# The attention core of a second transformer layer, moved from VectorE and GpSimd to TensorE

**Trace summary.** How to read it: one execution, slowest core, us unless ns; L and a number is a source line. 1 busy time by engine, 2 the same in 40 slices (tenths; PEclk the granted TensorE clock), 3 DMA queues, 4 the chain that set the end, 5 groups by cost and what they waited for, 6 DMA issues and landing times.

```text
span 547.7 us, 9536 instructions
## 1 busy us (share of the span) xinstructions
PE 425.0 (78%) x2728; PEld 272.9 (50%) x2729; DVE 342.2 (62%) x817; ACT 178.9 (33%) x415; POOL 142.3 (26%) x149
## 2 busy tenths in 40 slices
PE   3978889228998399999999985688578777776695
PEld 3633357115665166666666654444333445444463
DVE  5567938305656066665653325766766799999935
ACT  2232320004444144444345541112133444444310
POOL 2237000100000000000000007600460567677664
PEclk9997889659999599999999998567788999999998
DMA  8973775651114311111111115480121134333364
GB/s 286 435 315 135 148 165 132 122 118 41 40 38 107 62 41 38 38 54 49 38 42 59 49 40 182 134 384 1 58 98 38 48 97 114 96 105 96 78 185 141
DMA packets 53813, 60.91 MB, mean 111 GB/s; under 512 B 21505, under 2 KB 49538, under 8 KB 53026
## 3 DMA queue, kind: packets, MB, share of 16 engines
q1 hardware_dynamic: 49577, 51.26, 31.7%
q0 software_dynamic: 3072, 8.39, 4.5%
q10 hardware_dynamic: 1136, 0.92, 0.7%
HBM read 39.51 MB, written 20.84 MB: 110 GB/s over the span
## 4 chain that ended last, share of the span: by engine, by line
PE 43%; DVE 15%; DMA 13%; issue 11%; POOL 7%; SPq 6%; ACT 3%; DVEq 1%; ACTq 1%; POOLq 0%
PE ps L1339 7%; PE ps L1354 6%; PE ps L1262 6%; POOL stack L560 5%; PE ps L1439 4%; DMA k_parts<-xg 4%; DMA xg<-xg_scratch 4%; PE ps L1422 4%; DVE dots L1205 3%; SPq L418 3%; PE ps L1421 3%; DVE big L1199 3%; DMA xnb<-nmT 2%; PE ps L1388 2%; PE ps L1390 2%
## 5 line engine op out<-in xcount | busy, mean ns | idle before, releaser
L560 POOL DMA_INDIRECT stack<-yg_scratch,slot x32 | 31.0, 969 | 240.3 <-DMA yg_scratch<-yb 231.5
L1339 PE MATMUL ps<-wreg,xgT 128*128 x256 | 81.3, 441 | 0.6 <-ACT xgT L806 0.6
L959 DVE COPY xgT<-ps 128x256 f32<-128x256 f32 x32 | 13.6, 424 | 87.3 <-PE ps L1339 86.3
L1354 PE MATMUL ps<-wreg,hT 88*128 (+1 forms) x192 | 56.0, 400 | 3.3 <-issue 2.2
L1339 PEld LDWEIGHTS ps<-wreg,xgT 128*128 128x128 f32 x256 | 44.6, 194 | 11.5 <-issue 1.8
L587 POOL TENSOR_TENSOR big<-wreg 128x384 f32 (+1 forms) x32 | 37.1, 1160 | 43.5 <-DVE dots L1205 27.0
L553 POOL DMA_INDIRECT xg_scratch<-xnb,slot x32 | 32.9, 1028 | 53.0 <-DVE slot L915 43.8
L1332 PE MATMUL ps<-const,xg 128*128 128x128 f32 x128 | 25.7, 283 | 22.2 <-issue 18.4
L1346 PE MATMUL ps<-const,hh 128*88 128x128 f32 (+1 forms) x96 | 22.7, 290 | 24.5 <-DVE hh L970 24.3
L1288 PE MATMUL ps<-xnb,front 128*128 128x512 f32 (+1 forms) x80 | 39.6, 647 | 2.5 <-DVE wreg L947 2.5
L1024 DVE TENSOR_REDUCE nm<-ps 128x1024 f32 (+1 forms) x32 | 38.9, 1216 | 0.3 <-PE ps L1395 0.3
(11 more groups left out here) (187 smaller groups left out, 822.7 us busy)
## 6 DMA issues: line engine op xcount, KB each, us to landing
xg<-xg_scratch SPq DMA_DIRECT2D x64, 128.0 KB, 2.1
yg_scratch<-yb SPq DMA_DIRECT2D x64, 128.0 KB, 1.7
wreg<-in_w_in SPq DMA_DIRECT2D x1, 5632.0 KB
xg_scratch<-yb SPq DMA_DIRECT2D x1, 4096.0 KB, 19.1
wreg<-in_w_in SPq DMA_DIRECT2D x1, 4096.0 KB, 12.5
wreg<-in_w_out SPq DMA_DIRECT2D x1, 2816.0 KB
stack<-q_parts SPq DMA_DIRECT2D x6, 384.0 KB
wreg<-in_w_out SPq DMA_DIRECT2D x1, 2048.0 KB, 18.3
```

Source lines behind the costliest of these rows:

```text
L560: nc.gpsimd.indirect_dma_start(out=results[:, i, k, :], out_offset=None, in_=yg_dram[l], in_offset=bass.IndirectOffsetOnAxis(ap=slot[l][:, ...
L1339: last = mm(bank(1, 2 * width), xgT[:, c, :], w_in[l][:, bass.ds(e, 1), c, :].rearrange("p e n -> p (e n)"), start=c == 0, stop=c == DC - 1)
L1354: last = mm(bank(3, D), hT[0:kp, k, :], w_out[l][:, bass.ds(e, 1), k, :].rearrange("p e n -> p (e n)"), start=k == 0, stop=k == kc - 1)
```

**Old kernel.**

| what | value |
|---|---|
| device time, median of 3 (lowest to highest) | 550.84 us (547.35 to 552.52) |
| profiled execution, first to last instruction | span 547.7 us, 9536 instructions |
| busy: PE / DVE / ACT / POOL | 425.0 / 342.2 / 178.9 / 142.3 us |
| expert loop of layer 2, window 428 to 518 us: PE / DVE / ACT / POOL busy | 64.61 / 86.89 / 39.86 / 61.80 us |
| the same window: granted TensorE clock, DMA share | 1.00, 0.34 |
| before the loop, 395 to 428 us: PE / DVE / ACT / POOL busy | 25.73 / 21.82 / 11.41 / 12.80 us |
| behind the loop, 518 to 548 us: PE / DVE / ACT / POOL busy | 22.84 / 15.52 / 3.61 / 16.66 us |

**Reference program.**

```python
q = q * cos + _rotate_half(q) * sin
k = k * cos + _rotate_half(k) * sin
k = jnp.repeat(k, rep, axis=1)          # 8 heads to 16
v = jnp.repeat(v, rep, axis=1)
# _softmax_kernel: x / |x|, p = x @ R.T (8 values), [sin p, cos p] / sqrt(16)
qp = _softmax_kernel(q, rand_matrix)
kp = _softmax_kernel(k, rand_matrix)
kv = jnp.einsum('bhsf,bhsd->bsfd', kp, v)
out = jnp.einsum('bhsf,bsfd->bhsd', qp, kv)
out = out.reshape(b, s, HID)
return out @ Wo.T + bo
```

**Change tried.** The features are made batch by batch (four batches of 256 tokens) in transposed layout, 16 features on the partitions. ScalarE stores them to HBM, and GpSimd loads them back as `side`, where each of four groups of 16 partitions holds a quarter of a batch's tokens for all heads. Sine and cosine come from one activation, each with a bias and bounds of its own, so the angles exist twice. The values go to HBM and come back as `vals`, with zeros outside the blocks. The loop keeps only the experts' work. Behind it, in four rounds, TensorE makes the dots of all pairs of heads in products of 16 rows by 32 columns by 64 (`pairs`), VectorE multiplies them by a 0/1 mask that keeps pairs of the same batch (`products`), TensorE multiplies by the values (`mixed`), and ScalarE copies the result in the projection's layout. The shared expert's second product, the projection and the bias are then summed in one bank for each tile (`finished`). The store and reload of the attention, and the transposes of it, go away.

```diff
+SIDE = 4
+GROUPS = S // SIDE
+ROUNDS = 4
+PAIR = SIDE * G1
...
+        side = wreg[:, tail:tail + B * QKH1 * GROUPS].rearrange("p (h b t) -> p h b t", b=B, h=QKH1)
+        prod = wreg[:, tail + B * QKH1 * GROUPS:tail + B * QKH1 * GROUPS + ROUNDS * S]
+        assert tail + B * QKH1 * GROUPS + ROUNDS * S <= E * (IN0 + OUT0)
+        vals = xnb[:, 0:GROUPS * GROUPS].rearrange("p (s q n) -> p s q n", s=H1, q=SIDE)
+        raw = [prod[:, 0:NC1 * S], rotT0[:, 0:NC1 * S]]
+        turns = rt.rearrange("p k n -> p (k n)")
+        attnT = big[:, 0:DC * T].rearrange("p (c b h s) -> p c b h s", c=DC, b=B, h=H1)
...
+        def shared_banks(l, u):
+            return (2 * (u % 2), 2 * (u % 2) + 1) if l == 0 else ((6, 7), (3, 5))[u % 2]
...
-            def store_attention(i):
-                sp.wait_ge(core_done, i * RING[1] + RING[1])
-                sp.dma_start(attn1_dram.rearrange("h (i p) d -> i p h d", p=P)[bass.ds(i, 1), :, :, :].rearrange("i p h d -> (i p) h d"),
-                             xn[:, bass.ds(i, 1), :].rearrange("p i (h d) -> p (i h) d", h=H1)).then_inc(attn_stored, 16)
...
-            def products(j, r, turn):
-                if later(j, 2):
-                    pool.wait_ge(dots_done, j - 1)
-                pool.wait_ge(feat_ready, 2)
-                q, k, _ = core_parts(turn, r)
-                nc.gpsimd.tensor_tensor(prod_k[r % 2][:, 0:POOL_K], q[:, 0:POOL_K], k[:, 0:POOL_K], ALU.mult).then_inc(prod_k_ready, 1)
-                if later(j, 2):
-                    products_v(*core_before(j, r, turn))
-            def products_v(_, r, turn):
-                pool.wait_ge(qkv_ready[1], NT)
-                d, v = dots_and_values(turn, r)
-                nc.gpsimd.tensor_tensor(prod_v[r % 2][:, 0:POOL_V], d[:, 0:POOL_V], v[:, 0:POOL_V], ALU.mult).then_inc(prod_v_ready, 1)
             ring = RING[1]
-            for j in range(ring + 1):
-                products(j, j % ring, j // ring)
-            steps(pool, products, ring + 1, NBLK)
-            for j in range(NBLK - 2, NBLK):
-                pool.wait_ge(dots_done, j + 1)
-                products_v(j, j % ring, j // ring)
-            pool.wait_ge(prod_v_ready, NBLK)
-            pool.wait_ge(own_v, NBLK)
+            pool.wait_ge(sh_up[1], 2 * len(SCH1))
+            pool.wait_ge(scattered[1], 16 * TOP * NT)
+            nc.gpsimd.memset(vals, 0.0).then_inc(vals_zeroed, 1)
+            for b in range(B):
+                pool.wait_ge(feat_stored[b], 16 * TPB)
+                for q in range(SIDE):
+                    nc.gpsimd.dma_start(side[q * 32:q * 32 + HD1, :, b, :],
+                                        f_dram[:, :, b * S + q * GROUPS:b * S + (q + 1) * GROUPS].rearrange("h f t -> f h t")).then_inc(side_in, 16)
+            pool.wait_ge(vals_zeroed, 1)
+            pool.wait_ge(vals_stored, 16)
+            for ga in range(SIDE):
+                for b in range(B):
+                    nc.gpsimd.dma_start(vals[ga * PAIR + b:(ga + 1) * PAIR:B, :, :, ga * HD1:(ga + 1) * HD1].rearrange("p s q n -> p (s q) n"),
+                                        v_dram[b * S:(b + 1) * S, :].rearrange("(n ga) (g d) -> ga g n d", ga=SIDE, g=G1)[ga]).then_inc(vals_in, 16)
             for r in range(ring):
...
+            def features(b):
+                act.wait_ge(args_ready, b + 1)
+                activate(feat(b), by_tile(raw[b % 2]), ACT.Sin, bias=const[:, C_BIAS:C_BIAS + 1]).then_inc(feat_ready, 1)
+                act.wait_ge(feat_ready, b + 1)
+                for t in range(TPB):
+                    at = (b * TPB + t) * P
+                    act.dma_start(f_dram[:, :, at:at + P].rearrange("(c h) f t -> (h f) c t", c=NC1), feat(b)[:, t, :, :]).then_inc(feat_stored[b], 16)
...
+            squared(SIDE)
+            for b in range(2):
+                turned_out(2 * b)
+                turned_out(2 * b + 1)
+                squared(SIDE + 1 + b)
+                angles_out(b)
+            squared(NT - 1)
+            shared(1, SCH1, [0, 1])
+            features(0)
+            features(1)
+            for b in range(2, B):
+                turned_out(2 * b)
+                turned_out(2 * b + 1)
+                angles_out(b)
+            features(2)
             shared(1, SCH1, [2, 3])
+            features(3)
...
+            def mixed_out(k):
+                act.wait_ge(mixed_done, k + 1)
+                dst = big[:, 0:DC * T].rearrange("p (c n r k) -> p k c r n", c=DC, r=SIDE, k=ROUNDS)[:, k]
+                activate(dst, bank(6 + k % 2).rearrange("p (c r n) -> p c r n", c=DC, r=SIDE), ACT.Copy, scale=2.0 / HD1).then_inc(attnT_ready, 1)
+            for k in range(ROUNDS):
+                mixed_out(k)
...
+            def args(b):
+                dve.wait_ge(angle_ready, b + 1)
+                raw_ = raw[b % 2]
+                done.add(V.tensor_scalar(turns, raw_, float(1 / TWO_PI), const[:, C_TURN:C_TURN + 1], ALU.mult, ALU.add))
+                done.settle()
+                done.add(V.tensor_scalar(turns, turns, ROUND, None, ALU.add))
+                done.settle()
+                done.add(V.tensor_scalar(turns, turns, ROUND, None, ALU.subtract))
+                done.settle()
+                done.add(V.scalar_tensor_tensor(raw_, turns, -TURN_HI, raw_, ALU.mult, ALU.add))
+                done.settle()
+                done.add(V.scalar_tensor_tensor(raw_, turns, -TURN_LO, raw_, ALU.mult, ALU.add))
+                done.settle()
+                V.tensor_scalar(raw_, raw_, const[:, C_LOW:C_LOW + 1], const[:, C_HIGH:C_HIGH + 1], ALU.max, ALU.min).then_inc(args_ready, 1)
+                dve.wait_ge(args_ready, b + 1)
...
+            unit(0)
+            for i in range(SIDE, NT):
                 rotate(i)
-            done.settle()
-            done.add(V.tensor_scalar(ss[:], ss[:], 1e-12, None, ALU.max))
-            done.settle()
-            done.add(V.tensor_scalar(rnorm[:].bitcast(I32), ss[:].bitcast(I32), 1, None, ALU.logical_shift_right))
-            done.settle()
-            done.add(V.tensor_scalar(rnorm[:].bitcast(I32), rnorm[:].bitcast(I32), -1.0, RSQRT_GUESS, ALU.mult, ALU.add))
-            for _ in range(RSQRT_STEPS):
-                done.settle()
-                done.add(V.tensor_tensor(rsq[:], rnorm[:], rnorm[:], ALU.mult))
-                done.settle()
-                done.add(V.scalar_tensor_tensor(rsq[:], rsq[:], -0.5, ss[:], ALU.mult, ALU.mult))
-                done.settle()
-                done.add(V.scalar_tensor_tensor(rnorm[:], rsq[:], 1.5, rnorm[:], ALU.add, ALU.mult))
-            done.settle()
-            shared(1, SCH1, [0])
-            dve.wait_ge(angle_ready, NT)
-            by_head = angle.rearrange("p (n f) -> p n f", f=FE1)
-            done.add(V.tensor_tensor(by_head, by_head, rnorm[:, :, :].rearrange("p i h -> p (i h)").unsqueeze(2)
-                                     .broadcast_to([P, NS, FE1]), ALU.mult))
-            done.settle()
-            half_turn = 3.1415925
-            done.add(V.tensor_scalar(turns, angle, float(1 / TWO_PI), ROUND, ALU.mult, ALU.add))
-            done.settle()
-            done.add(V.tensor_scalar(turns, turns, ROUND, None, ALU.subtract))
-            done.settle()
-            done.add(V.scalar_tensor_tensor(reduced, turns, -TURN_HI, angle, ALU.mult, ALU.add))
-            done.settle()
-            done.add(V.scalar_tensor_tensor(reduced, turns, -TURN_LO, reduced, ALU.mult, ALU.add))
-            done.settle()
-            V.tensor_scalar(reduced, reduced, -half_turn, half_turn, ALU.max, ALU.min).then_inc(args_ready, 1)
-            shared(1, SCH1, [1])
-            dve.wait_ge(sine_ready, 2)
-            V.tensor_scalar(feat[:, :, :, FE1:HD1].rearrange("p i h f -> p (i h) f"), turns.rearrange("p (n f) -> p n f", f=FE1),
-                            -2.0, 1.0, ALU.mult, ALU.add).then_inc(feat_ready, 1)
+            unit(1)
+            shared(1, SCH1, [0, 1])
+            for b in range(3):
+                args(b)
             shared(1, SCH1, [2, 3])
-            dve.wait_ge(feat_ready, 2)
-            def own_dots(j, r, turn):
-                if later(j, 2):
-                    dve.wait_ge(dots_done, j - 1)
-                q, k, _ = core_parts(turn, r)
-                V.tensor_tensor(prod_k[r % 2][:, POOL_K:], q[:, POOL_K:], k[:, POOL_K:], ALU.mult).then_inc(own_k, 1)
-            def own_values(j, r, turn):
-                dve.wait_ge(dots_done, j + 1)
-                if later(j, 2):
-                    dve.wait_ge(core_done, j - 1)
-                d, v = dots_and_values(turn, r)
-                V.tensor_tensor(prod_v[r % 2][:, POOL_V:], d[:, POOL_V:], v[:, POOL_V:], ALU.mult).then_inc(own_v, 1)
-            def sum_dots(j, r):
-                dve.wait_ge(own_k, j + 1)
-                dve.wait_ge(prod_k_ready, j + 1)
-                V.tensor_reduce(dots[:, r, :].rearrange("p (h g) -> p h g", h=HPS), prod_k[r % 2], AX.X, ALU.add).then_inc(dots_done, 1)
-            def sum_values(j, r, turn):
```

(168 more changed lines are left out.)

201 lines of the change are left out of this document (69 added, 132 removed).

**Outcome.** The kernel now needs 6.0% more time.

The kernel after takes 583.4 us (579.29 to 586.86), the kernel before 549.78 us. The ratio is 1.060, with a 95% interval of 1.052 to 1.068: slower. The profiled execution is the fastest of its four, 579.29 us. Some executions of the kernel before were disturbed and are slower; the ratios here leave these out, the medians do not.

What follows compares the result with a forecast made beforehand. The prediction took VectorE to bound the second layer's expert loop before the change and TensorE to set its step after. Its terms were 550.8 - 24 + 6 + 23 = 556 us, with a range of 539 to 580 us.

Steps and rivals of the forecast that it cites:

- The loop 24 us shorter: Second layer's expert loop: VectorE keeps only gating, TensorE sets the step; 32 steps at 0.74 us less save 24 us.
- The loop starts 6 us later: Ahead of the loop: angles reduced over both feature halves, last batch's sines before ScalarE's first gate; start 6 us later.
- 23 us more behind the loop: Behind the loop: TensorE's own chain of 51 us (rounds 28, sums 18, rest some 5), 23 us more than before.
- GpSimd's 32 DMAs open the range upwards: In the shorter loop: GpSimd also issues 32 small-piece DMAs; if late, pairs and gathers wait; no size given.

**Why the prediction was wrong.**

**The main cause of the measured outcome** is the new chain behind the loop, as the prediction said: 55.8 us instead of 28.6 us. With its four rounds left out (pairs, mask, second product, copy) the stretch took 29.3 us, the gathers set the end again, and the kernel took 556.6 us instead of 583.4. Before the change, TensorE's work behind the loop ran under the gathers. In the kernel after the last gather is issued at 545.5 us, but TensorE works until 573.9 us, so the end waits for TensorE. The late start of the loop (+18.5 us) and the faster loop (-14.6 us) nearly cancel. The prediction had the direction right, but at 556 us, with a range up to 580, it fell short of 583.4: it took 12.5 us too little for the late start, 9.4 us too much for the faster loop and 4.2 us too little for the chain behind it.

**"The loop 24 us shorter", as VectorE no longer sets its step**: the mechanism was right. The steps went from 2.89 to 2.0 to 2.15 us apart, since VectorE keeps only the gate. The term was mis-sized: 14.6 us. Some 5 us went to late blocks: with the rounds left out the loop took 76.1 us, with GpSimd's 32 loads left out too 71.1 us, and the block loads early in the loop landed in 2.1 us instead of 5.4. Another 2 us went to the first two steps, 3.10 and 3.31 us at a clock of 0.50, which ran after TensorE had been idle for 8.42 us; where it had been idle for 0.56 us only, they took 2.01 and 2.43 us at full clock.

The Trainium skill, DMA: Bandwidth & Descriptors, section Specifications, asks for transfers of at least 512 B for full rate; these loads have pieces of 256 B and 64 B. The trace is in line with it, as 96 KB and even 32 KB took a median of 5.8 us to land, and the engines were full at 146 GB/s, where they moved 430 GB/s elsewhere in the same kernel. But no run here varies the size of the pieces alone, and with the loads held back the waits for late blocks stood beside the 96 KB loads in pieces of 256 B only, none beside the 32 KB loads in pieces of 64 B; so the piece size alone does not decide it.

**"The loop starts 6 us later"**: this is the step that failed most. It was 18.5 us, counted from the first gather of the first layer's results. The prediction counted the doubled angle work and one sine, and nothing for waits between the engines. But each engine keeps the order of its program: copies that TensorE needed stood behind sines that waited for VectorE (12.72 us idle), and the last batch's angles stood behind the shared expert's gates. Moving ScalarE's copies forward brought the loop 9.9 us closer to the shared expert's first product, and moving the last batch ahead of the gates another 6.2 us (the kernel took 578.8 us with the first move and 575.1 us with both). Together these are 16.0 us, with all of the angle work still done. Of these, 2.1 us are one VectorE operation that had waited beside GpSimd's memset. What is left of the 18.5 us is 2.5 us, or 7.1 us if the 107.0 us of the kernel with both moves, from the first gather to the loop, are held against the 99.9 before the change (its stretch ahead of the shared expert's products took 75.0 us at a clock of 0.73, against 70.4 us at 0.81 in the kernel after). Either way it is the smaller part; no run halves the angle work, so what of this rest the doubling costs is not shown.

**"23 us more behind the loop", for four rounds and eight tiles of sums**: 27.2 us. Its parts erred both ways. A round of pairs was priced at 4.6 us and took 3.13 to 3.40, 25 to 27 ns an instruction instead of 36; whether the 16 separate parts of the array do this is not shown, as the products that gave the 36 ns also move 128 columns instead of 64. The second product was priced at 1.2 us a round and took 2.3 to 2.6. The four rounds were priced at 28 us and took 27.9 (13.1, 5.0 for the mask, 9.8), which is luck: the pairs fell 5.3 us below their price and the second product rose 5.0 us above its own. The miss is in the sums, priced at 18 us, which took 22.3. That was a slip in the multiplication: eight tiles of ten instructions, at four in 1.13 us, are 22.6 us.

The clock has a part in these times. Windows of the kernel after (window and its length, busy us of each engine, then the granted clock, DMA share, GB/s):

```profile
522.20:525.45 3.25, 3.10 (x128) 2.82 (x128) 0.00 (x1) 0.00 (x0) 0.00 (x0) 0.86 0.15 45
526.80:529.37 2.57, 2.55 (x44) 2.45 (x49) 0.00 (x0) 0.00 (x0) 1.96 (x3) 0.50 0.19 54
529.37:532.79 3.42, 3.32 (x128) 2.88 (x128) 0.00 (x1) 3.07 (x1) 2.72 (x3) 0.50 0.44 120
551.60:556.00 4.40, 4.38 (x11) 2.87 (x11) 0.00 (x0) 0.00 (x0) 0.00 (x0) 0.59 0.00 0
556.00:573.90 17.90, 17.85 (x71) 12.05 (x70) 9.75 (x22) 0.00 (x0) 0.00 (x0) 1.00 0.14 48
```

The clock is at the lower of its two levels (1.2 of 2.4 GHz) in much of the rounds, where TensorE pauses for each mask, and in most of the first tile of sums, whose first four instructions take 2.07 us; from 556 us on it is 1.00 and they take 1.06. With the rounds left out the clock behind the loop was 1.00 from 525.9 to 548.9 us. At full clock a tile takes 2.54 us (1.06 + 0.86 + 0.62), so eight take 20.3: some 2 us of the 22.3 are the low clock. The second product ran at 0.50 to 0.58 in all rounds, so no run shows it at full clock.

**"GpSimd's 32 DMAs open the range upwards", as the pairs and the gathers would wait for them**: they did cost time, but through the blocks' loads in the loop, not by delaying the pairs or the gathers. Holding them back in groups did not help: three blocks came late beside groups of feature loads, and the kernel took 586.4 us.

**What stays open**: with ScalarE's copies and the last batch both moved forward and the loads as they are, the kernel still took 575 us. A form without those loads but with the rounds was not run, and neither was one with the shared expert's second product placed where TensorE waits in the rounds.

**What to carry to other kernels.**

Work that is moved off a busy engine to "behind the loop" is free only as long as something else ends later there. Add up the new engine's whole chain, with its waits, take off what set the end before (here 55.8 less 28.6 us), and hold the difference against the gain (here 14.6 us). When a preparation is cut into batches that pass over four engines, walk through each engine's program and ask what stands ahead of the piece that another engine waits for: order alone was worth 16 us between the shared expert's first product and the loop. Loads that are issued beside a loop can be paid by that loop's own loads: here the 32 loads of small pieces cost it some 5 us.

**What the runs showed of the hardware.**

A round of pairs takes nearly the same at different clocks: 128 matrix instructions took 3.25 us at 0.86 and 3.42 us at 0.50, 25 and 27 ns each, and the other two rounds 3.27 and 3.29 us at 0.77 and 0.78. So their time hardly follows the granted clock, whereas four instructions of 256 columns took 2.07 us at the low clock and 1.06 us at full clock. What bounds the pairs is not shown. The Trainium skill, TensorEngine Tiling (Array Packing), section Instruction Overhead, gives each matmul an overhead of about 60 cycles; an estimate from it is 25 ns at full clock, 29 ns at 0.86 and 50 ns at 0.50. The trace is near it at 0.86, with 25 ns, but not at 0.50, where 27 ns were measured.

VectorE's first operation on the last batch's angles, one tensor_scalar, took 2.72 us in the kernel after, beside GpSimd's memset of 3.52 us that began 1.2 us ahead of it, and ended 0.4 us after that memset. The same operation took 0.62 us for the other batches, and also for the last one where it ran ahead of the memset. A VectorE multiplication of 0.69 us (L938), with one input in PSUM, that ran beside the same memset took no longer than usual. The Trainium skill, SBUF — State Buffer, section Who interferes with whom, says that VectorE in the modes that use two ports, which tensor_scalar can enter and tensor_tensor cannot, contends with GpSimd for a port pair, and that the one that comes second waits for the whole instruction of the first. The trace is in line with it; in which mode VectorE ran it does not show.
